# A four-layer graph network on 32 graphs: weight preparation at later places in the engines' programs, two adjacency loads in the plan, and a new order of the steps

### Which function is being tuned?

```python
# layers 0, 1, 3 (attention); adj is symmetric, with its diagonal set
Wh = h @ W;  e = leaky_relu(Wh @ a_own + (Wh @ a_other).T, 0.2)
p = softmax(where(adj > 0, e, NEG), axis=...)   # rows; layer 3: columns
out = relu(p @ Wh)            # layer 0; layer 1: p @ Wh; layer 3: elu(p @ Wh)
# layer 2 (two convolutions, each followed by elu)
deg = maximum((adj == 1).sum(axis), 1)
h = elu(h @ w_root + b + (mask.T @ h / deg) @ w_rel)
```

### What was edited?

The time of the plan's first step on each engine and of all others is new, and with it the order in which steps of different graphs and layers follow each other. STARTS goes from 61.813 to 61.800 units per graph. The preparation steps stand later in the programs relative to graph 0: `w1t` behind graph 0's `vl:0:3` instead of between `tn:0:0` and `tn:0:1`; `g1` behind `qq:0:3` instead of ahead of the last two masks; `g3` just ahead of `pl:0:3` instead of behind `qq:0:0`; `hi3` behind `ex:0:3`; the four `ch` behind `ro:0:3` and the four `cl` behind `rs:1:1`, instead of ahead of `ex:0:1` and of `ad:0:0`. The adjacencies of graphs 1 and 2 were loaded at the start and are now loaded at the graphs' `la` in the plan; graph 3's is still loaded right after the last `cl`. The work itself stays as it was.

```diff
-PE_PREPARE = [(25.78, 'w1t', 0)]
-ACT_PREPARE = [(21.10, 'hi0', 0), (30.45, 'hi1', 0), (44.98, 'hi3', 0), (48.21, 'ch', 0), (48.23, 'ch', 1), (48.25, 'ch', 2), (48.27, 'ch', 3)]
-DVE_PREPARE = [(24.84, 'g0', 0), (31.88, 'g1', 0), (45.27, 'g3', 0)]
-POOL_PREPARE = [(48.20, 'lo3', 0), (51.87, 'cl', 0), (51.89, 'cl', 1), (51.91, 'cl', 2), (51.93, 'cl', 3)]
+PE_PREPARE = [(64.17, 'w1t', 0)]
+ACT_PREPARE = [(50.05, 'hi0', 0), (65.96, 'hi1', 0), (86.81, 'hi3', 0), (100.58, 'ch', 0), (100.60, 'ch', 1), (100.62, 'ch', 2), (100.64, 'ch', 3)]
+DVE_PREPARE = [(53.17, 'g0', 0), (79.56, 'g1', 0), (95.99, 'g3', 0)]
+POOL_PREPARE = [(75.68, 'lo3', 0), (104.64, 'cl', 0), (104.66, 'cl', 1), (104.68, 'cl', 2), (104.70, 'cl', 3)]
 PE_PLAN = """
-    25.526:tn:0:0 27.867:tn:0:1 30.411:vl:0:0 30.819:vl:0:1 37.574:vl:0:2 39.710:vl:0:3 41.900:ot:0:0
-    48.798:tr:0:0 55.163:tr:0:1 57.299:pd:0:0 61.744:tr:0:2 62.094:pd:0:1 65.490:tr:0:3 66.832:pd:0:2
-    69.636:pd:0:3 73.760:tn:1:0 76.759:tn:1:1 77.256:vl:1:0 79.451:vl:1:1 83.766:vl:1:2 86.494:vl:1:3
-    87.624:ot:1:0 95.458:tr:1:0 101.878:tr:1:1 102.637:pd:1:0 107.997:tr:1:2 108.458:pd:1:1 110.976:tr:1:3
-    113.956:pd:1:2 123.041:pd:1:3 124.035:tn:2:0 129.134:wc:0:0 131.030:tn:2:1 133.836:wc:0:1 134.983:wc:0:2
...
+    50.855:tn:0:0 57.907:tn:0:1 57.965:vl:0:0 61.128:vl:0:1 61.323:vl:0:2 64.154:vl:0:3 65.939:ot:0:0
+    75.729:tr:0:0 78.405:tr:0:1 79.368:pd:0:0 82.646:tr:0:2 83.691:pd:0:1 90.653:tr:0:3 92.456:pd:0:2
+    97.165:pd:0:3 101.178:tn:1:0 106.896:tn:1:1 108.901:vl:1:0 111.143:vl:1:1 111.944:vl:1:2 115.921:vl:1:3
+    117.196:ot:1:0 123.112:tr:1:0 127.639:tr:1:1 130.193:pd:1:0 131.740:tr:1:2 134.623:pd:1:1 137.671:tr:1:3
+    137.744:pd:1:2 143.616:pd:1:3 150.844:tn:2:0 156.652:tn:2:1 158.600:wc:0:0 161.505:wc:0:1 164.124:wc:0:2
...
 ACT_PLAN = """
-    25.526:hi:0:0 27.867:hi:0:1 31.629:cp:0:0 37.602:cp:0:1 40.699:cp:0:2 41.148:wh:0:0 41.900:cp:0:3
-    45.178:pr:0:0 45.466:wh:0:1 45.525:pr:0:1 45.954:wh:0:2 46.978:ex:0:0 48.649:wh:0:3 50.525:pr:0:2
-    50.992:tp:0:0 51.561:ex:0:1 52.156:pr:0:3 55.163:tp:0:1 56.906:ex:0:2 57.652:ro:0:0 61.930:tp:0:2
-    62.718:ex:0:3 65.814:ro:0:1 66.847:tp:0:3 68.807:ro:0:2 71.905:ro:0:3 74.585:hi:1:0 76.864:hi:1:1
...
+    52.878:hi:0:0 57.907:hi:0:1 59.642:cp:0:0 63.241:wh:0:0 64.102:cp:0:1 65.266:wh:0:1 65.433:cp:0:2
+    65.939:cp:0:3 67.573:wh:0:2 72.140:pr:0:0 73.654:pr:0:1 74.389:ex:0:0 74.864:pr:0:2 75.661:wh:0:3
+    75.678:tp:0:0 76.552:ex:0:1 76.895:pr:0:3 79.590:tp:0:1 81.130:ex:0:2 81.490:ro:0:0 86.639:tp:0:2
+    86.792:ex:0:3 88.482:ro:0:1 92.979:tp:0:3 94.445:ro:0:2 100.563:ro:0:3 103.613:hi:1:0 107.700:hi:1:1
...
 DVE_PLAN = """
-    6.773:st:0:0 17.761:av:0:0 18.811:st:0:1 20.148:av:0:1 23.225:nm:0:0 24.834:nm:0:1 27.506:lo:0:0
-    30.489:mk:0:0 30.819:lo:0:1 38.392:mk:1:0 41.330:mk:2:0 45.179:qq:0:0 47.951:qq:0:1 53.220:iv:0:0
-    55.073:pl:0:0 56.345:qq:0:2 60.833:pl:0:1 60.860:qq:0:3 62.204:iv:0:1 62.287:pl:0:2 63.154:iv:0:2
-    66.347:iv:0:3 69.174:pl:0:3 69.556:st:1:0 71.269:av:1:0 72.710:nm:1:0 72.980:st:1:1 73.834:av:1:1
...
+    28.217:st:0:0 38.324:av:0:0 47.832:st:0:1 47.833:av:0:1 50.855:nm:0:0 51.965:nm:0:1 54.594:lo:0:0
+    57.907:lo:0:1 59.969:mk:0:0 64.912:mk:1:0 66.069:mk:2:0 73.249:qq:0:0 73.705:qq:0:1 76.188:qq:0:2
+    77.162:pl:0:0 77.317:iv:0:0 79.520:qq:0:3 80.958:pl:0:1 88.454:iv:0:1 89.510:pl:0:2 91.537:iv:0:2
+    95.968:pl:0:3 97.344:st:1:0 99.317:iv:0:3 99.468:av:1:0 101.178:nm:1:0 102.952:st:1:1 103.708:av:1:1
...
 POOL_PLAN = """
-    17.568:la:0:0 23.225:rs:0:0 24.834:rs:0:1 41.618:wl:0:0 47.721:wl:0:1 48.754:wl:0:2 50.597:wl:0:3
-    65.280:ad:0:0 68.411:ad:0:1 68.888:ad:0:2 72.849:rs:1:0 73.307:ad:0:3 74.185:rs:1:1 89.708:wl:1:0
...
+    47.473:la:0:0 49.884:rs:0:0 50.751:rs:0:1 66.330:wl:0:0 71.337:wl:0:1 75.205:wl:0:2 75.661:wl:0:3
+    87.270:ad:0:0 93.525:ad:0:1 98.757:ad:0:2 99.468:rs:1:0 101.303:ad:0:3 104.616:rs:1:1 116.241:wl:1:0
...
 SP_PLAN = """
-    0.000:lx:0:0 214.313:td:3:0 280.490:ou:3:0
+    0.000:lx:0:0 194.028:td:3:0 308.551:ou:3:0
...
@@ -303,12 +303,13 @@
                 pool.dma_start(adj_cast(s), adj[SLOTS * n + s].rearrange("(t p) j -> p t j", p=P))\
                     .then_inc(adj_in[s], DMA)
 
-            for s in range(SLOTS - 1):
-                load_adj(s, 0)
+            load_adj(0, 0)
             for s, n, what, i, t in steps_of(POOL_PLAN, POOL_PREPARE):
                 if what == "la" and n:
                     pool.wait_ge(att_ps[s], 12 * n)
                     load_adj(s, n)
+                elif what == "la" and s in (1, 2):
+                    load_adj(s, 0)
                 elif what == "lo3":
                     pool.wait_ge(hi_done, 3)
                     pool.tensor_tensor(wg_lo[2][:, :, 0:D], w3_raw, wg_hi[2][:, :, 0:D].bitcast(F32), ALU.subtract)\
```

More of the change, by code:

```diff
@@ L30 @@
-DVE_PREPARE = [(24.84, 'g0', 0), (31.88, 'g1', 0), (45.27, 'g3', 0)]
-POOL_PREPARE = [(48.20, 'lo3', 0), (51.87, 'cl', 0), (51.89, 'cl', 1), (51.91, 'cl', 2), (51.93, 'cl', 3)]
-PE_PLAN = """
-    25.526:tn:0:0 27.867:tn:0:1 30.411:vl:0:0 30.819:vl:0:1 37.574:vl:0:2 39.710:vl:0:3 41.900:ot:0:0
-    48.798:tr:0:0 55.163:tr:0:1 57.299:pd:0:0 61.744:tr:0:2 62.094:pd:0:1 65.490:tr:0:3 66.832:pd:0:2
-    69.636:pd:0:3 73.760:tn:1:0 76.759:tn:1:1 77.256:vl:1:0 79.451:vl:1:1 83.766:vl:1:2 86.494:vl:1:3
-    87.624:ot:1:0 95.458:tr:1:0 101.878:tr:1:1 102.637:pd:1:0 107.997:tr:1:2 108.458:pd:1:1 110.976:tr:1:3
-    113.956:pd:1:2 123.041:pd:1:3 124.035:tn:2:0 129.134:wc:0:0 131.030:tn:2:1 133.836:wc:0:1 134.983:wc:0:2
[L38 to L41, removed]
+STARTS = [0.000, 61.800, 123.600, 185.400, 247.200, 309.000, 370.800, 432.600, 494.400, 556.200, 618.000,
+          679.800, 741.600, 803.400, 865.200, 927.000, 988.800, 1050.600, 1112.400, 1174.200, 1236.000,
+          1297.800, 1359.600, 1421.400, 1483.200, 1545.000, 1606.800, 1668.600, 1730.400, 1792.200,
+          1854.000, 1915.800]
@@ new lines @@
+PE_PREPARE = [(64.17, 'w1t', 0)]
+ACT_PREPARE = [(50.05, 'hi0', 0), (65.96, 'hi1', 0), (86.81, 'hi3', 0), (100.58, 'ch', 0), (100.60, 'ch', 1), (100.62, 'ch', 2), (100.64, 'ch', 3)]
+DVE_PREPARE = [(53.17, 'g0', 0), (79.56, 'g1', 0), (95.99, 'g3', 0)]
+POOL_PREPARE = [(75.68, 'lo3', 0), (104.64, 'cl', 0), (104.66, 'cl', 1), (104.68, 'cl', 2), (104.70, 'cl', 3)]
+PE_PLAN = """
+    50.855:tn:0:0 57.907:tn:0:1 57.965:vl:0:0 61.128:vl:0:1 61.323:vl:0:2 64.154:vl:0:3 65.939:ot:0:0
[3 more added lines that the diff above has]
+    137.744:pd:1:2 143.616:pd:1:3 150.844:tn:2:0 156.652:tn:2:1 158.600:wc:0:0 161.505:wc:0:1 164.124:wc:0:2
+    166.671:wc:0:3 172.831:ag:0:0 173.121:ag:0:1 178.542:ag:0:2 182.587:ag:0:3 184.243:tn:3:0 189.078:wc:1:0
+    190.017:tn:3:1 195.879:wc:1:1 197.224:wc:1:2 201.881:wc:1:3 208.420:ag:1:0 213.265:ag:1:1 217.954:ag:1:2
+    218.842:ag:1:3 235.775:tn:4:0 242.870:tn:4:1 244.840:vl:3:0 249.548:vl:3:1 249.698:vl:3:2 252.239:vl:3:3
+    254.794:ot:3:0 285.855:pd:3:0 287.908:pd:3:1 291.502:pd:3:2 292.870:pd:3:3
@@ L42 @@
 """
 ACT_PLAN = """
-    25.526:hi:0:0 27.867:hi:0:1 31.629:cp:0:0 37.602:cp:0:1 40.699:cp:0:2 41.148:wh:0:0 41.900:cp:0:3
-    45.178:pr:0:0 45.466:wh:0:1 45.525:pr:0:1 45.954:wh:0:2 46.978:ex:0:0 48.649:wh:0:3 50.525:pr:0:2
-    50.992:tp:0:0 51.561:ex:0:1 52.156:pr:0:3 55.163:tp:0:1 56.906:ex:0:2 57.652:ro:0:0 61.930:tp:0:2
-    62.718:ex:0:3 65.814:ro:0:1 66.847:tp:0:3 68.807:ro:0:2 71.905:ro:0:3 74.585:hi:1:0 76.864:hi:1:1
-    79.377:cp:1:0 80.034:cp:1:1 81.041:wh:1:0 83.142:wh:1:1 83.766:cp:1:2 85.779:wh:1:2 86.494:cp:1:3
@@ new lines @@
+    65.939:cp:0:3 67.573:wh:0:2 72.140:pr:0:0 73.654:pr:0:1 74.389:ex:0:0 74.864:pr:0:2 75.661:wh:0:3
+    75.678:tp:0:0 76.552:ex:0:1 76.895:pr:0:3 79.590:tp:0:1 81.130:ex:0:2 81.490:ro:0:0 86.639:tp:0:2
+    86.792:ex:0:3 88.482:ro:0:1 92.979:tp:0:3 94.445:ro:0:2 100.563:ro:0:3 103.613:hi:1:0 107.700:hi:1:1
+    109.514:cp:1:0 109.919:wh:1:0 112.971:cp:1:1 112.972:wh:1:1 113.253:cp:1:2 114.012:wh:1:2 116.137:cp:1:3
+    117.525:wh:1:3 118.822:pr:1:0 120.807:pr:1:1 121.726:ex:1:0 123.429:pr:1:2 126.577:tp:1:0 127.639:ex:1:1
@@ new lines @@
+    128.787:pr:1:3 129.061:ex:1:2 129.073:tp:1:1 134.689:ex:1:3 135.926:tp:1:2 139.096:tp:1:3 150.844:hi:2:0
+    156.652:hi:2:1 162.309:yh:0:0 163.739:yh:0:1 168.167:yh:0:2 168.509:yh:0:3 178.358:cn:0:0 180.066:ce:0:0
+    185.316:hi:3:0 187.784:cn:0:1 189.100:ce:0:1 192.952:hi:3:1 193.183:yh:1:0 198.229:yh:1:1 200.337:yh:1:2
+    204.582:yh:1:3 219.651:cn:1:0 223.132:ce:1:0 223.487:cn:1:1 224.156:ce:1:1 231.860:nm:3:0 235.662:nm:3:1
+    237.212:hi:4:0 243.472:hi:4:1 249.188:cp:3:0 251.325:cp:3:1 253.850:cp:3:2 254.793:cp:3:3 259.355:pr:3:0
@@ L59 @@
+    259.560:pr:3:1 260.906:ex:3:0 261.056:pr:3:2 261.463:hp:3:0 263.069:ex:3:1 263.976:sc:3:0 267.686:hp:3:1
+    268.566:wh:3:0 271.764:ex:3:2 272.401:pr:3:3 273.635:hp:3:2 275.729:sc:3:1 277.566:sc:3:2 277.841:wh:3:1
+    278.652:ex:3:3 279.326:wh:3:2 279.725:hp:3:3 281.265:sc:3:3 283.239:wh:3:3 287.025:on:3:0 289.437:ox:3:0
```

(34 more changed lines are left out.)

### What does the profiler show before the change?

How to read it: one execution, slowest core, us unless ns; L and a number is a source line. 1 busy time by engine, 2 the same in 40 slices (tenths; PEclk the granted TensorE clock), 3 DMA queues, 4 the chain that set the end, 5 groups by cost and what they waited for, 6 DMA issues and landing times.

```text
span 1834.9 us, 39300 instructions
## 1 busy us (share of the span) xinstructions
PE 1765.2 (96%) x13188; PEld 1657.1 (90%) x13188; DVE 1678.6 (91%) x4736; ACT 1575.6 (86%) x3784; POOL 1035.8 (56%) x1457
## 2 busy tenths in 40 slices
PE   4899999999999999999999999999999999999994
PEld 3889999999999999999999999999999999999974
DVE  5899999999999999999999999999999999999872
ACT  4669988889988889988888988888988888998875
POOL 4445556665556665556665556665556665555554
PEclk8999999999999999999999999999999999999997
DMA  6100222202222201222210222211222210221010
GB/s 155 24 13 1 47 47 47 41 11 43 47 47 48 44 15 37 47 47 47 47 24 25 47 47 47 47 24 24 47 47 47 47 25 24 47 47 36 24 24 24
DMA packets 123142, 72.53 MB, mean 40 GB/s; under 512 B 71360, under 2 KB 122560, under 8 KB 122944
## 3 DMA queue, kind: packets, MB, share of 16 engines
q1 hardware_dynamic: 106048, 53.24, 12.5%
q0 software_dynamic: 16896, 16.78, 6.1%
HBM read 53.22 MB, written 16.78 MB: 38 GB/s over the span
## 4 chain that ended last, share of the span: by engine, by line
PE 56%; ACT 25%; DVE 14%; issue 4%; POOL 1%; DMA 1%; SPq 0%; POOLq 0%; DVEq 0%; ACTq 0%
PE ps L581 14%; PE ps L583 13%; PE ps L582 13%; ACT ht_hi L379 5%; DVE prob L534 5%; ACT prob L402 4%; PE ps L650 4%; PE ps L698 4%; ACT prob L406 4%; PE ps L701 4%; ACT h L383 4%; PE ps L617 3%; ACT ht_hi L386 2%; DVE edge L485 2%; DVE pl L570 2%
## 5 line engine op out<-in xcount | busy, mean ns | idle before, releaser
L336 POOL TENSOR_TENSOR ht_lo<-h,ht_hi 128x256 fp32r<-128x256 f32 x384 | 308.5, 813 | 455.5 <-ACT ht_hi L386 447.2
L583 PE MATMUL ps<-ht_hi,pl 128*128 128x256 f32 x1536 | 434.9, 283 | 0.0
L534 DVE CUSTOM_DVE_ANT_0 prob<-prob,pen 128x512 f32<-128x512 f32 x384 | 312.4, 825 | 11.6 <-ACT prob L402 11.5
L583 PEld LDWEIGHTS ps<-ht_hi,pl 128*128 128x128 f32 x1536 | 292.8, 191 | 0.0
L406 ACT ACTIVATE prob<-prob,neg_max 128x512 f32<-128x512 f32 x384 | 284.7, 749 | 2.2 <-DVE neg_max L534 2.2
L402 ACT ACTIVATE prob<-ps,h 128x512 f32<-128x512 f32 x384 | 271.7, 719 | 1.6 <-PE ps L642 1.2
L340 POOL TENSOR_TENSOR pl<-prob,edge 128x512 fp32r<-128x512 f32 x128 | 165.4, 1292 | 154.6 <-ACT edge L396 152.7
L581 PE MATMUL ps<-wg_hi,ht_hi 128*128 128x258 f32 x768 | 237.9, 310 | 4.6 <-DVE ht_lo L522 4.4
L582 PE MATMUL ps<-wg_lo,ht_hi 128*128 128x258 f32 x768 | 219.5, 286 | 0.0
L583 PE MATMUL ps<-wg_hi,ht_lo 128*128 128x258 f32 x768 | 219.5, 286 | 0.0
L379 ACT ACTIVATE ht_hi<-ps 128x512 fp32r<-128x512 f32 x320 | 191.2, 598 | 32.8 <-PE ps L617 32.6
(11 more groups left out here) (93 smaller groups left out, 5676.5 us busy)
## 6 DMA issues: line engine op xcount, KB each, us to landing
xs<-x SPq DMA_DIRECT2D x32, 512.0 KB, 3.9
prob<-adj POOLq DMA_DIRECT2D x32, 512.0 KB, 5.6
out<-xs SPq DMA_DIRECT2D x32, 512.0 KB, 3.8
pen<-pen SPq DMA_TRANSPOSE x128, 3.4
tprob<-L_gnn_a SPq DMA_DIRECT2D x2, 256.0 KB, 8.7
prob<-L_gnn_w_root SPq DMA_DIRECT2D x2, 256.0 KB, 13.4
prob<-L_gnn_w_rel SPq DMA_DIRECT2D x2, 256.0 KB, 10.2
tprob<-L_gnn_W SPq DMA_DIRECT2D x1, 256.0 KB, 4.0
```

Source lines behind the costliest of these rows:

```text
L336: pool.tensor_tensor(ht_lo[s][:, t, :], h[s][:, t, 0:D], ht_hi[s][:, t, 0:D].bitcast(F32), ALU.subtract).then_inc(whl_ready[s], 1)
L534: dve.tensor_tensor_reduce(prob[s][:, t, :], prob[s][:, t, :], penalties[s][:, t, :], -1.0, -LOWEST, ALU.add, ALU.min, neg_max[s][:, t:t + ...
L583: mm = pe.matmul(acc, ll, rh, start=False, stop=(j == len(pairs) - 1))
```

### How fast was the old version?

| | before |
|---|---|
| median of 3 runs | 1838.43 us (1837.96 to 1838.47) |
| the profiled execution's own time | 1837.15 us |
| its span in the trace | 1834.9 us |
| PE busy | 1765.2 us, 96% of the span |
| DVE busy | 1678.6 us, 91% |
| ACT busy | 1575.6 us, 86% |
| POOL busy | 1035.8 us, 56% |
| x load, adjacency load: issue to landing (median) | 3.9 us, 5.6 us |

### Faster or slower?

Slower: a run takes 2.6% more time than it did.

| | before | changed |
|---|---|---|
| median | 1838.36 us (1836.59 to 1838.51, 6 runs) | 1886.71 us (1884.47 to 1888.10, 6 runs) |
| ratio to before | | 1.0264 (95% interval 1.0250 to 1.0277) |
| the profiled execution's own time; its span | 1837.15; 1834.9 us | 1884.47; 1882.3 us |

The loss is 48.4 us. (One correction to the description of the change: in the changed plan `g3` stands at 95.99 and `pl:0:3` at 95.968, so `g3` runs right behind `pl:0:3`, not ahead of it.)

A forecast was written before the change was run, and what follows sets the result against it. The prediction took TensorE to set the pace in the steady stretch, with only the start open: 1838.4 us less about 9 us gained there plus about 2 us taken back gave 1831.4 us, range 1824 to 1838 us.

The forecast's parts named there:

- TensorE is busy for 615 of 618 us, so hardly anything can come off, and a new order can only leave the idle share or widen it: Steady stretch: TensorE, busy 615.27 of 618 us, sets the pace; no matmul goes away, so hardly any gain there.
- The sum, 1838.4 - 9 + 2: Whole kernel: 1838.4 us before, less about 9 us gained at the start, plus about 2 us taken back, giving 1831.4 us.
- its rival, 0.4 us more per graph: Steady stretch: TensorE waits about 0.4 us more per graph, 13 us in all, about 1844 us; slower by over 0.2%: 0.10.
- The preparation moved behind the layer 0 products frees about 9 us at the start: Start: layer 0 products begin about 5 us earlier; later layer 3 vectors free roughly 4 us of a softmax tile wait.
- That adjacency 1 might be waited for: Graph 1's masks: adjacency 1 queues behind adjacency 3, 5.6 us a load; with the moved steps, about 2 us taken back.
- The end keeps its shape: End of the kernel: no change, as the last graph stands at nearly the same point when its predecessor finishes.

### Why was the prediction wrong?

**What happened.** The kernel became 2.6% slower, 1838.4 to 1886.7 us. The main cause is the new order of the steps, which costs 1.80 us per graph (56.50 us instead of 54.70) at an even rate. With the new order and the old places of the preparation and the loads the kernel took 1885.9 us; with the old order and the new places, 1838.9 us. The time goes where TensorE's transposes of the normalised input (`tn`) wait for VectorE's normalisations (`nm`). A normalisation of layer 1 or 2 can start only after the last attention product of the layer before, and the new order gives TensorE less other work until it is done: 2.7 us instead of 5.5 ahead of the first transposes of layer 1, and 7.0 instead of 8.3 ahead of the second of layer 2. From the product to the end of the normalisation it takes 3.0 and 8.5 us there, about as before (3.3 and 8.3). At the first transposes of layer 2 TensorE's other work is as before, and the normalisation takes 0.39 us more. These three start late by 0.54, 1.00 and 0.49 us per graph, where they were late by 0.16 us in all. This is read from the traces; no run put TensorE's steps back alone.

The second condition is GpSimd's element work. It makes the normalisations long in both orders, and in the new one there is no time for it: with GpSimd's low parts and additions cut to 8 columns in both kernels and each order left as it was, the two took 1802.7 and 1808.0 us, 5.3 us apart instead of 48.4.

**"TensorE is busy for 615 of 618 us, so hardly anything can come off, and a new order can only leave the idle share or widen it": this step failed.** The sum, 1838.4 - 9 + 2, priced the steady stretch at nothing, and 1.80 us per graph came there. The sentence allows for a widening, but the forecast gave a slower outcome 1 chance in 10, and its rival, 0.4 us more per graph, was of the right kind but sized at less than a quarter of what came. That TensorE was 99.6% busy says that the old order just fits, and nothing about how close it is to waiting. In the kernel before, TensorE began the two transposes of layer 2 only 0.15 and 0.21 us after the end of the normalisations, and 0.15 us is what it takes where TensorE waits. The order of 306 steps per graph was replaced, and the forecast weighed only the start. It should have said that the sign was open.

**"The preparation moved behind the layer 0 products frees about 9 us at the start": the parts came, the sum did not.** The first product of graph 0 did begin earlier, at 12.1 us instead of 16.9, 4.8 us where 5 were forecast. With the old order and only the preparation and the loads changed, the last product of layer 0 began 7.2 us earlier (34.2 against 41.4 us). The kernel as a whole took 1838.9 us, a ratio of 1.0006 (0.9996 to 1.0015). In that run's trace the time is given back by 72 us, where graph 0 was 0.4 us later than before. The longest wait of VectorE on the way is at graph 1's mask: adjacency 1 is issued behind 5.07 us of weight low parts on GpSimd and behind adjacency 3, lands 8.06 us after its issue, and VectorE stands 2.5 us for it, with graph 0's next steps queued behind. That adjacency 1 might be waited for was forecast. With the moved steps it was priced at 2 us, and together they cost the whole gain; how much is due to each is not shown. In the changed kernel graph 0's last product ended 3.3 us earlier and graph 1's 1.6 us.

**"The end keeps its shape": right within 1 us.** From graph 28's last product to graph 31's it is 106.9 us before and 107.6 us after.

**The parts of the loss.** Of the time per graph, 0.44 us went when the adjacency load was put behind a variance step of another graph on GpSimd, where it had stood 2.35 us per graph waiting for a slot; the kernel took 1873.2 us. With that and four more entries moved, one of them VectorE's elu step of layer 2 (`cx:1:1`) from ahead of another graph's layer 1 normalisation to behind it, the kernel took 1861.2 us. The late start of the first transposes of layer 1, 0.54 us per graph, had gone. The other two, 0.49 and 1.00 us per graph, stayed in every kernel with the new order and GpSimd's full work. The four figures sum to 2.47 us; the old order had 0.69 us of lateness of its own, most of it at other steps, and without that 1.78 us are left.

**What GpSimd's work costs in either order.** The overlap with GpSimd costs VectorE about the same in both: all of its instructions sum to 62.7 us per graph before and 62.8 us after. Before, more of it fell on the softmax step (826 ns against 730) and less on the normalisation (727 ns against 828). TensorE waits for the second. But the three normalisations lay beside GpSimd's element work for nearly their whole length in both orders and got longer by only 0.07, 0.39 and 0.11 us, against 0.74 us for a pair with no such work beside it. So their lengthening from one order to the other makes at most 0.57 us of the 1.80; at the first transposes of layer 1 and the second of layer 2 the larger part is that TensorE arrives sooner.

The traces of the changed order also show which instructions are touched. The normalisation is a tensor-scalar operation from SBUF to SBUF and went from 828 to 497 ns when GpSimd's work was cut; the operation that adds a bias from SBUF to a value from PSUM stayed at 413 ns. By the Trainium skill, page "SBUF — State Buffer", section "Who interferes with whom", VectorE shares one pair of SBUF ports with GpSimd, uses it in its 2-port modes or with two SBUF inputs, and "whoever issues first gets the shared pair for the whole instruction". The traces here agree on these two: the first is touched and the second is not. That the pair is held for a whole instruction is not shown by itself; one pair of normalisations took 1.99 us, 1.25 us more than the 0.74 us of an undisturbed one, with GpSimd's element work beside 1.84 us of it.
